# Two cross-attentions restructured (contexts projected once, the second as one pipeline of 32 query tiles) and Mamba's tap folding moved into feed forward

**Profile.** One profiled execution on the slowest core, in us unless ns is written; L12 is line 12 of the kernel. 1 busy time (PEld: TensorE's weight loads), 2 busy tenths in 40 slices (PEclk: granted clock), 3 DMA queues, 4 the chain that ended last, 5 costly groups with the idle time before them and its releaser, 6 DMA issues. The chain is left out here.

```text
span 7473.7 us, 73694 instructions
## 1 busy us (share of the span) xinstructions
PE 6473.7 (87%) x20214; PEld 2654.4 (36%) x20214; DVE 5238.5 (70%) x6128; ACT 3723.9 (50%) x6868; POOL 4715.1 (63%) x2258
## 2 busy tenths in 40 slices
PE   7999999899998888888888888888888888788798
PEld 3444444454443333222233322333323333223344
DVE  3444444443321699999999999999999999975523
ACT  4444444321221566666666666666666666652232
POOL 3333333310000699999999999999999999961100
PEclk9999999888998999898998989989989999899898
DMA  2000000000000233233233332332323323330000
GB/s 68 0 0 0 0 0 0 17 0 0 15 0 3 70 70 83 66 86 80 66 85 70 73 90 63 85 78 65 85 70 82 80 63 85 75 81 3 0 0 23
DMA packets 206029, 351.51 MB, mean 47 GB/s; under 512 B 34208, under 2 KB 43104, under 8 KB 205456
## 3 DMA queue, kind: packets, MB, share of 16 engines
q1 hardware_dynamic: 205712, 347.96, 19.5%
HBM read 189.18 MB, written 6.62 MB: 26 GB/s over the span
## 5 line engine op out<-in xcount | busy, mean ns | idle before, releaser
L2137 POOL TENSOR_TENSOR work<-work,weights 128x1024 f32<-128x1024 f32 x1152 | 2691.0, 2360 | 19.0 <-DMA weights<-mamba_bc 13.1
L1994 PE MATMUL banks<-work 128*64 128x512 f32 x4608 | 1379.8, 681 | 631.2 <-POOL work L2142 616.8
L2056 DVE TENSOR_TENSOR_SCAN banks<-banks,work 128x512 f32<-128x512 f32 x1296 | 1619.9, 1273 | 71.2 <-ACT banks L2103 67.3
L2103 ACT ACTIVATE banks<-work 128x512 f32<-128x512 f32 x2304 | 1497.6, 680 | 67.0 <-DVE work L1820 43.2
L2056 DVE TENSOR_TENSOR_SCAN work<-banks,work 128x512 f32<-128x512 f32 x1008 | 1266.3, 1271 | 126.0 <-ACT banks L2103 79.1
L2142 POOL TENSOR_TENSOR work<-work,weights 128x1024 f32<-128x1024 f32 x504 | 1187.5, 2356 | 88.4 <-ACT work L1712 88.3
L1558 PE MATMUL banks<-work,weights 128*128 128x512 f32 (+31 forms) x3796 | 1161.6, 457 | 5.3 <-DVE work L1793 3.0
L498 POOL TENSOR_TENSOR work<-work 128x1024 f32<-128x1024 f32 x256 | 484.2, 1893 | 897.8 <-DVE work L413 897.8
L1558 PEld LDWEIGHTS banks<-work,weights 128*128 128x128 f32 x3796 | 642.7, 192 | 619.9 <-issue 540.6
L1838 DVE TENSOR_TENSOR work<-banks,weights 128x512 f32<-128x512 f32 x1296 | 855.7, 672 | 0.0
L1994 PEld LDWEIGHTS banks<-work 128*64 128x64 f32 x4608 | 268.0, 145 | 1506.3 <-POOL work L2142 920.8
(11 more groups left out here) (249 smaller groups left out, 8054.3 us busy)
## 6 DMA issues: line engine op xcount, KB each, us to landing
weights<-mamba_bc SPq DMA_DIRECT2D x592, 256.0 KB, 5.0
work<-work SPq DMA_DIRECT2D x1160, 128.0 KB, 2.3
weights<-in_in_w SPq DMA_DIRECT2D x10, 512.0 KB, 4.0
weights<-in_conv_rows SPq DMA_DIRECT2D x20, 256.0 KB, 5.0
X<-in_xT SPq DMA_DIRECT2D x2, 2048.0 KB, 11.1
out_T<-X SPq DMA_DIRECT2D x8, 512.0 KB, 3.3
weights<-in_out_w SPq DMA_DIRECT2D x5, 512.0 KB, 4.0
mamba_bc<-work SPq DMA_DIRECT2D x37, 64.0 KB, 1.6
```

What stands on the lines that cost most here:

```text
L1994: mm = e.matmul(ybank[k % 2][64 * h:64 * h + 64, :], fold, ring_pair(n, j)[:, h, :], start=False, stop=(a == SP_ - 1))
L2056: e.tensor_tensor_scan(ub if by_pool(j) else da, da, ub, state[:, i:i + 1], ALU.mult, ALU.add).then_inc(scanned, 1)
L2103: e.activation(banks[:, slot_of(i), :], dt_rep[:, k % 2, h, :], ACT.Exp, scale=decay[:, f:f + 1]).then_inc(da_full, 1)
L2137: e.tensor_tensor(ring_pair(n, j), u_rep[:, k % 2], bc[:, a, 0, :].unsqueeze(1).to_broadcast([P, 2, TC]), ALU.mult) \
```

**Timings so far.**

| what | value |
|---|---|
| time, median of 3 runs | 7473.52 us (7463.63 to 7479.03) |
| profiled execution: its own time, its span | 7475.48 us, 7473.7 us |
| busy share TensorE, VectorE, ScalarE, GpSimd | 87%, 70%, 50%, 63% |
| first cross-attention, about 1408 to 2000 us of the span | clock 0.85 to 0.89 of full speed in most of it |
| Mamba loop, 2465 to 6600 us | GpSimd busy 4007.71 us, VectorE 3916.29 us, TensorE 3512.11 us |
| second cross-attention, about 6709 to 7067 us | in 200 us of it TensorE busy 160.38 us, VectorE 123.08 us |
| tap folding on GpSimd, five layers' worth (L1862, L1866, L1869) | 18.6 + 18.6 + 11.7 us |

**Computes.**

```python
x = L0(x, ctx)   # self-attention, cross-attention (16 heads of 64), gated feed forward
x = L1(x, ctx)   # 64 prepended rows, 4 Mamba layers, final norm
x = L2(x, ctx)   # cross-attention (16 heads of 16), feed forward
x = L3(x, ctx)   # one more attention

# the cross-attention of L0 (h = 16 heads of 64, inner 1024)
h = ln(x, g2, be2)
q, k, v = h @ Wq2, ctx @ Wk2, ctx @ Wv2            # split into heads
attn = softmax(q k^T / 8)                          # 512 x 64 for each head
x = (attn v) @ Wo2 + bo2 + x

# the cross-attention of L2 (16 heads of 16, inner 256)
xn, yn = ln(x, ln1_w, ln1_b), ln(ctx, ln2_w, ln2_b)
q, (k, v) = xn @ Wq, split(yn @ Wkv)
attn = softmax(q k^T / 4)
x = x + (attn v) @ Wproj + bproj

# in each Mamba layer: a projection and a causal convolution of 4 taps over the rows
xz = x @ in_proj.T;  xi, z = split(xz)
xi = silu(conv4(xi, conv_w) + conv_b)
```

**Change tried.**

- `cross_attention` becomes `cross_attention_0`. The keys and values of all 8 batches are projected once, copied by VectorE and ScalarE into `k_all` and `v_all`, stored to DRAM, and brought back by DMA, batch by batch, into double-buffered block-diagonal tiles that GpSimd has cleared. The norm of the next batch is scaled before the mixed heads are copied. The batch loop of TensorE, VectorE and ScalarE is unrolled.
- `cross_attention_2` gets its own function: the context norm runs beside the first norm, contexts are projected once and go through DRAM likewise (10 block transfers for each batch), and the 8 batches of 4 query tiles are one sequence of 32 tiles, in which transposes run two tiles behind scores, and norm, query projection, mixing and output projection of neighbouring batches are slotted between tiles. The product with the values uses blocks of 32 columns in place of 128.
- Taps of all four layers are folded by GpSimd during the first feed forward and stored to DRAM; Mamba loads them ready.
- In Mamba's two starting passes the products with the output weights, whose data are empty, are replaced by 2-column ones.
- After Mamba its semaphores are cleared and freed, with a barrier.

```diff
+def cross_attention_0(core):
+    k_all, _ = core.area(at, tiles, B * M)
+    v_all, _ = core.area(at, B // 2, INNER)
+    kblk, at = core.area(at, 2, tiles, 2 * M)
+    vblk, at = core.area(at, 2, tiles, P)
...
+    def kv_product(e, i, k, r):
+        if i < tiles:
+            return e.matmul(kv_bank(i), wk[0:r, k, i * P:(i + 1) * P], core.C[0:r, k, :], start=(k == 0), stop=(k == 1))
+        p, half = divmod(i - tiles, 2)
+        return e.matmul(kv_bank(i), core.C[0:r, k, p * P:(p + 1) * P], wv[0:r, k, half * 512:half * 512 + 512], start=(k == 0), stop=(k == 1))
...
+            def bring_blocks(b):
+                for h in range(2):
+                    own, f = slice(h * M, h * M + M), h * width
+                    e.dma_start(kblk[own, b % 2, :, h * M:h * M + M], k_dram[own, :, b * M:(b + 1) * M]).then_inc(blocks_in[b % 2], 16)
+                    e.dma_start(vblk[own, b % 2, :, f:f + width], v_dram[b // 2, b % 2 * M:b % 2 * M + M, :, f:f + width]) \
+                        .then_inc(blocks_in[b % 2], 16)
...
+            for b in range(2, B):
+                e.wait_ge(ln.s_free, 1 + (b - 1) * S_SHARE)
+                bring_blocks(b)
...
-            norm_pe(e, core, nm, ln, V, S, 0, x_in(0), core.mean_d, squared, T)
-            project_context(0)
+            norm_mean_pe(e, core, ln, V, x_in(0), core.mean_d, T)
+            for at in range(0, OUTPUTS, GROUP):
+                some = range(at, min(at + GROUP, OUTPUTS))
...
+                for k, r in enumerate(CROWS):
+                    for i in some:
+                        mm = kv_product(e, i, k, r)
...
+                if at == GROUP:
+                    norm_variance_pe(e, core, nm, ln, S, 0, x_in(0), core.mean_d, squared, T)
...
-                if more:
-                    project_context(b + 1)
...
 def cross_attention_2(core):
-    cross_attention(core, "cross2", 0, [(0, 2, D), (512, 2, D), (1024, 2, D), (1536, 2, D)], 16, 16,
-                    ("l1w", "l1b"), "bproj", ("l2w", "l2b"), lambda e: load_last(e, core))
+    TILES, BEHIND_T = B * QT, 2
...
+            for n in range(TILES + BEHIND_T):          # TensorE
+                b, t = divmod(n, QT)
+                if n < TILES:
+                    if t == 0:
+                        e.wait_ge(ln.v_free, v_begin(b) - (KD if b > 1 else 0))
+                        e.wait_ge(ln.s_free, s_begin(b))
+                        e.wait_ge(blocks_in[b % 2], BLOCKS * (b // 2 + 1))
+                    if n >= 2:
+                        e.wait_ge(shifted, n - 1)
+                    for m in range(tiles):
+                        mm = e.matmul(banks[:, 2 * (n % 2) + m, :], q[:, m, t * P:(t + 1) * P], kblk[:, b % 2, m, :], start=True, stop=True)
+                    mm.then_inc(s_full, 1)
+                    if b + 1 < B and t == 0:
+                        norm_mean_pe(e, core, ln, V, x_in(b + 1), core.mean_d, T)
+                    if b + 1 < B and t == 1:
+                        norm_variance_pe(e, core, nm, ln, S, b + 1, x_in(b + 1), core.mean_d, squared, T)
+                    if b > 0 and t == 2:
+                        mix(b - 1)
+                    if b + 1 < B and t == 3:
+                        project_queries(b + 1)
+                    if b > 0 and t == 3:
+                        project_out(b - 1)
+                if n >= BEHIND_T:
+                    turn(n - BEHIND_T)
...
 def feed_forward_0(core):
-                 lambda e: load_mamba(e, core, 0))
+                 lambda e: load_mamba(e, core), lambda e: fold_taps(e, core))
...
+def fold_taps(e, core):                                # GpSimd, in the first feed forward
+    for layer in range(LAYERS):
+        raw, taps = fold_part(core, layer, TAPS - 1), [fold_part(core, layer, j) for j in range(TAPS - 1)]
+        e.wait_ge(core.taps_raw[layer % 2], RAW_LOAD * (layer // 2 + 1))
+        for tap in taps:
+            e.tensor_tensor(tap[:, 1, :], raw[:, 1, :], tap[:, 0, :], ALU.mult).then_inc(core.taps_folded, 1)
...
+def store_taps(e, core, layer):
+    e.wait_ge(core.taps_folded, 7 * (layer + 1))
+    e.dma_start(core.taps[layer], core.work[:, at:at + TAPS * KD * DI]).then_inc(core.taps_stored, 16)
...
@@ mamba @@
-            for k in range(KI):
-                mm = e.matmul(ybank[1], out_w[:, k, P:D], gone[:, k, :], start=(k == 0), stop=(k == KI - 1))
+            if N[1] >= 0:
+                for k in range(KI):
+                    mm = e.matmul(ybank[1], out_w[:, k, P:D], gone[:, k, :], start=(k == 0), stop=(k == KI - 1))
+            else:
+                mm = e.matmul(ybank[1][:, 0:2], core.ident[:], core.ident[:, 0:2], start=True, stop=True)
...
-            for third in range(3):
-                fold_taps(e, 0, third)
...
-                                fold_taps(e, layer + 1, third)
...
@@ build @@
+            first = len(core.taken)
             stage(core)
+            if stage is mamba:
+                core.release(first)
```

More of the change, by code:

```diff
@@ L88, in __init__, with release @@
         self.w_loaded = [self.sem("w0_loaded"), self.sem("w1_loaded")]
[L89 removed]
+        self.context_lanes = Lanes(self, "context")
         self.w_count = [0, 0]
     def sem(self, name):
[L93 removed]
+        self.taken.append(self.nc.alloc_semaphore(name=name))
+        return self.taken[-1]
+    def release(self, first):
+        self.nc.clear_and_free_semaphores(self.taken[first:])
+        del self.taken[first:]
+        self.nc.all_engine_barrier()
     def v(self, name, j=0, n=1):
@@ L505, in lanes_of @@
     return ((core.lane_v, ln.v_free, ln.v_full, V), (core.lane_s, ln.s_free, ln.s_full, S))
[L508 to L540, removed]
+def cross_attention_0(core):
+    width, heads, side = DH0, H0, 1
+    tiles = INNER // P
     at = 0
@@ L547, in cross_attention @@
     mixed, at = core.area(at, tiles, T)
+    k_all, _ = core.area(at, tiles, B * M)
     probs, at = core.area(at, QT, heads * M)
[L549 to L554, removed]
+    v_all, _ = core.area(at, B // 2, INNER)
+    probsT, at = core.area(at, tiles, T)
+    kblk, at = core.area(at, 2, tiles, 2 * M)
+    vblk, at = core.area(at, 2, tiles, P)
     rowmax, at = core.area(at, QT, heads)
     rowsum, at = core.area(at, QT, heads)
[L557 to L562, removed]
+    wq, wk, wv, wo = (wview(core, side, 2048 * j, 2 if j < 3 else 8, INNER if j < 3 else D) for j in range(4))
+    name = "cross0"
     ln, nm = Lanes(core, name), Norm(core, name)
-    masks_ready, vmask_ready = core.sem(f"{name}_kmask"), core.sem(f"{name}_vmask")
-    ctx_ready = core.sem(f"{name}_ctx_ready")
+    cleared, copied = core.sem(f"{name}_cleared"), [core.sem(f"{name}_copied_dve"), core.sem(f"{name}_copied_act")]
+    laid, kv_full = core.sem(f"{name}_laid"), core.sem(f"{name}_kv_full")
+    blocks_in = [core.sem(f"{name}_blocks0"), core.sem(f"{name}_blocks1")]
     s_full = core.sem(f"{name}_scores")
@@ new lines, in _ @@
+            e.wait_ge(copied[0], tiles // 2)
+            e.wait_ge(copied[1], tiles // 2)
+            e.dma_start(k_dram, k_all).then_inc(laid, 16)
+            e.wait_ge(copied[0], tiles)
+            e.wait_ge(copied[1], tiles)
+            e.dma_start(v_dram.rearrange("c p t f -> p c (t f)"), v_all).then_inc(laid, 16)
+            e.wait_ge(cleared, 2)
+            e.wait_ge(laid, 32)
+            bring_blocks(0)
+            bring_blocks(1)
+            for b in range(2, B):
+                e.wait_ge(ln.s_free, 1 + (b - 1) * S_SHARE)
+                bring_blocks(b)
@@ L608, in bring_context @@
[L608 to L617, removed]
-                if more:
-                    e.wait_ge(ln.v_free, v_start(b))
-                    bring_context(b + 1)
+            e.memset(kblk, 0.0).then_inc(cleared, 1)
@@ L621, in body @@
+            e.memset(vblk, 0.0).then_inc(cleared, 1)
+            with e.Fori(0, B) as b:
                 for t in range(QT):
@@ L658, in project_out @@
                 V.add()
-            def body(b, earlier, more):
-                v_round(V, b)
-                S.round(b, S_SHARE, 1)
+            for b in range(B):
+                more = b < B - 1
                 lanes = lanes_of(core, ln, V, S)
@@ L673, in body @@
                 e.wait_ge(ln.s_free, S())
+                e.wait_ge(blocks_in[b % 2], 64 * (b // 2 + 1))
+                if b == 0:
+                    e.wait_ge(copied[0], tiles)
+                    e.wait_ge(copied[1], tiles)
                 for i in range(QT):
@@ L692, in body @@
                         e.wait_ge(ts_free, b * QT + 1)
-                    for c in range(chunks):
+                    for c in range(tiles):
                         mm = e.transpose(banks[:, T_BANK[t] + c // 4, c % 4 * P:(c % 4 + 1) * P],
@@ L704, in body @@
                         e.wait_ge(free, c(-1 if m // 2 > 1 else 0))
[L705 to L708, removed]
+                    e.matmul(out_bank(m), vblk[:, b % 2, m, :], probsT[:, m, :], start=True, stop=True).then_inc(full, 1)
                     c.add()
-                if more:
```

(107 more changed lines are left out.)

403 lines of the change are left out of this document (300 added, 103 removed).

**Predicted.** TensorE was taken to pace both cross-attentions and GpSimd Mamba. Savings of 113, 45 and 50 us, less 3 for a barrier, made 205 us off 7473.5: 7269 us predicted, range 7225 to 7318.

**Effect.** The edit saved 2.9% of the run time.

The kernel after takes 7253.14 us (median of 4 runs, 7249.64 to 7256.44); the kernel before took 7472.6 us beside it. The ratio is 0.9707, with a 95% interval of 0.969 to 0.9724, so it is faster, by 219.5 us. The profiled execution has a span of 7247.8 us, against 7473.7 us before.

What follows compares the result with a forecast made beforehand.

Steps and rivals of the forecast that it cites:

- repeated context projections: First cross-attention: taking projections, their clock cost and a wait out of seven repeats saves 128 us, 113 after the one-time charge.
- the query projection slowed by the clock behind them: First cross-attention: after context projections the clock has fallen, so 32 records take 16.6 us instead of about 14.
- a short wait: First cross-attention: a wait of 0.79 us in each of seven repeats goes together with the context projections.
- What is paid once: First cross-attention: projecting all contexts takes 64 records, 29 us warm, partly in the first norm's gaps; 15 us net charged.
- The second cross-attention: TensorE sets its pace; a batch falls from 40.85 to about 34 us in seven repeats, saving 45 us with start costs.
- The stage's start: Second cross-attention: storing, reloading and waiting for ten small block transfers before the first scores costs about 4 us.
- Mamba was predicted: Mamba: GpSimd sets the pace; moving the folding out and dropping empty output products saves 50 us.
- the 36 passes of the loop: Mamba loop: four GpSimd foldings of 9.75 us lie on the path; removing them saves 35 us of 39.
- the wait for the folded taps at the start: Mamba's start: of TensorE's 15.87 us wait, ended by the first folding, about 8.6 us go.
- The empty output products: Mamba's start: TensorE's output products with empty data go, saving 7 us.
- the barrier after Mamba: After Mamba: the extra barrier costs 3 us.
- strongest way to a slower kernel: Cross-attentions: tile-by-tile blocking, bare cold projections and transfers, instruction fetching at 25 us a batch give 7670 us; slower had 0.02.

**Why the prediction was right, and which steps of it were not.**

The prediction was 7269 us in a range of 7225 to 7318, faster with 0.96; 7253.14 us were measured, 219.5 us faster where 205 had been summed. The main cause was foreseen, two terms of the sum were mis-sized, and one came out right partly by luck. The sum's terms, one by one:

**The repeated context projections of the first cross-attention are the main cause.** The stage fell by 120.4 us of the 225.9 that the two profiled spans differ by. The prediction took 128 us out of the seven repeats: the projections, the query projection slowed by the clock behind them, and a short wait. From the first query projection to the stage's end the time fell by 127.8 us (555.5 before, 427.7 after): 124.7 in the seven repeats, and 3.1 in the last batch, whose query projection too runs faster (13.97 us in place of 17.04). With the repeated projections and the spreading behind them left out of the kernel before, so that seven batches attend to the first batch's context, and nothing else changed, the kernel took 7374.7 us, 102.6 us less than the kernel before took beside it, and the stage 104.8 us less. So the greater part of the stage's gain is this work; the way through DRAM and the unrolled streams are how each batch still gets its own context, not where the time is won. In that run TensorE also waited 2.7 us in each batch for the next norm, which had been hidden behind the projections. The change moved that norm ahead; with it put back behind the copies, and nothing else, the kernel after took 7277.8 us, 24.6 more, the stage 23.6 more, and a batch 55.3 us, not 52.66. The prediction took the norm as ready in time and did not name this as a condition. The parts add up: 104.8 for the work and 23.6 for the order, less the 7.4 paid once, make 121.0 us of the 120.4.

**The clock was the smaller part of a batch's gain, and the prediction counted it.** Before, the granted clock went from 1.00 to 0.83 and 0.50 during the context products, although the profile shows TensorE without a gap (10.00 us busy in a window of 10.00), and the query projection behind them took 16.6 us. After, the stage's mean clock is 1.00 and the projection takes 13.97 us. With the products left out of the kernel before, it took 14.00 us in five of seven batches and 15.7 in two. Which property of these products lets the clock fall was not tested. The page "TensorE: Matmul & The Clock Gate" of the Trainium skill, section "What's actually happening", says that a gate halves the clock by how busy the array has been lately; the trace agrees as to the two levels, 0.50 and 1.00, and adds that an engine reported as busy throughout can still lose its clock.

**What is paid once was half of what was charged.** The prediction charged 15 us net for projecting all contexts ahead of the batches. It was 7.4 us: the stage's first query projection starts 33.2 us in, against 25.8. The old start also projected one batch's context, in some 18 us, and did it at a granted clock of 0.50. The new start projects all eight in some 30 us at a clock of 1.00; the first 24 of its 64 records, 0.46 us each, stand between the norm's two products, where TensorE had waited 2.75 us before.

**The second cross-attention came out at the predicted batch time, but not by a path that the prediction had named.** The prediction stepped through tiles and put a batch at about 34 us; measured were 34.0, from 40.85. It gave no terms for the 34. Of the 34.0 us, TensorE was busy 26.8 and idle 7.2, and some 3 us of the busy time were a fallen clock. The mixing (the product with the values) fell from 7.13 to 1.92 us with blocks of 32 columns: four narrow products that write different partitions ran beside each other. In the kernel after, this bought nothing in a steady batch: with mixing of 128 columns put back, it took 7.03 us and a batch still 34.1 us. What set the batch was the chain of scaling on VectorE, bias on ScalarE and query projection on TensorE, and the clock. The scalings took 2.96 us in place of 1.42, beside GpSimd's division; TensorE idled 3.6 us; and the projection then took 5.1 to 6.8 us, not 3.7, at a fallen clock. Two runs show this. Filling the idle time with four matmuls of no use, the scalings left as they were, gave 7238.6 us and 31.0 us for a batch; this is 3.1 us less than with the wide mixing, so the narrow mixing does pay once the clock is kept. Moving the scaling ahead of the row sum, away from GpSimd's division, gave 7230.4 us and 30.9 us. So that the batch time met the estimate is partly luck: the prediction's sum had neither the wait, nor the contention, nor the clock in it, which together took back what the narrow mixing had won. The stage's start was predicted 4 us longer and was 1.7 us shorter (35.2 us to the first scores, 36.8 before): the two norms now run beside each other, and that pays for 8.3 us of waiting for block transfers. In all the stage gave 52.4 us where 45 were summed.

**Mamba was predicted within 3 us, for the stated reason.** Of 50 us, 47.4 came: 34.9 in the 36 passes of the loop (predicted 35) and 13.1 ahead of the first store (predicted 15.6), with 0.6 lost again at the end. Of these, the wait for the folded taps at the start gave 8.7 us (8.6 predicted). The empty output products gave 4.4 us, not the 7 summed, since short waits for ScalarE (0.44 and 1.33 us) now show behind them. GpSimd was and is the engine that sets the loop. With 33.4 us of multiplications whose results nobody reads put back into the loop (and 1.6 us of waiting with them), the kernel took 7288.8 us, 35.6 more, and the loop 31.7 more. The first feed forward, in which the folding now runs, took 1.0 us more.

**The rest.** For the barrier after Mamba 3 us were charged; the final norm behind it grew by 2.5 us. ScalarE's wait at the start of that block grew by 0.65 us only (24.68 to 25.33); the other 2 us were not traced to a cause, though the mean clock in that stage was 0.88 after and 1.00 before. The last two stages, whose code is the same, took 2.9 and 3.4 us less, and the prepended rows 2.0 us less, with mean clocks of 0.98 and 0.99, 0.70 and 0.73, 0.55 and 0.67 before and after; why the clock was a little higher in them is open. The prediction's strongest way to a slower kernel was that the unrolled instruction streams must be fetched while they run. Nothing of it shows: from the second batch on, a batch of the first cross-attention took 52.66 us every time, with no wait that fetching would explain, and the two instruction queues moved 3.75 MB in place of 3.55 in the whole span. No run took the unrolling back alone.

**What to carry to other kernels.**

Work repeated for each batch on the engine that sets the pace is worth its own time, and the clock that it costs the work behind it, less the wait that it had been covering; look for that wait before summing, and move its cause ahead in the same change. An engine reported as busy can still have lost its clock, as TensorE had here behind its 64-column products, so read the granted clock of 10 us windows and not only the busy share. In a pipeline over tiles, a faster step can turn into idle time, and the idle time into a lower clock, until nothing is left of the gain: find the wait just ahead of the step that starts late, and shorten what it waits for or fill it.

**What the runs showed of the hardware.**

- Four matmuls of 32 columns each, to different groups of 32 partitions of one bank, ran beside each other in float32: 16 records in 1.92 us, where 16 records of 128 columns took 7.03 us, 3.7 times as long. The Trainium skill's page "TensorEngine Tiling (Array Packing)", section "Tiling Modes", lists four tiles of 128x32; the trace agrees.
- A VectorE operation with two operands in SBUF, the on-chip memory, and a GpSimd operation held each other up. Two scalings took 2.96 us and the division 2.25 us when they overlapped, against 1.40 and 1.90 us apart; one scaling took 0.66 us and the other 2.39. The page "SBUF — State Buffer" of the Trainium skill, section "SBUF: two separate sides", calls the shared port pair an exclusive lock for the whole instruction. The times agree: GpSimd, starting 0.16 us after the first scaling, lost 0.35 us, and the pair of scalings lost 1.5 us, nearly all of it in the second.
- An idle time of 3.60 us of TensorE was followed by a projection at 6.76 and 5.11 us where 3.70 is the time at the full clock, and one of 1.35 us was not (3.67 us). After an idle time of 2.09 us the next product took 1.96 us in one batch and 3.42 us in the next, so the wait just ahead does not decide it alone.
- GpSimd's multiplications of 128x512 did not all cost the same: 1.27 us in the folding before, 1.04 us in the run that put equal work back with one tile as both operands. No run tells why.
